# A fused attention and ternary feed-forward kernel on eight cores: input flips split over two blocks, first-value products spread over three units

**Profiler page.** How to read it: one execution, slowest core, us unless ns; L and a number is a source line. 1 busy time by engine, 2 the same in 40 slices (tenths; PEclk the granted TensorE clock), 3 DMA queues, 4 the chain that set the end, 5 groups by cost and what they waited for, 6 DMA issues and landing times.

```text
span 4301.6 us, 82106 instructions; the slowest of 8 cores (4293.8 to 4301.7 us)
## 1 busy us (share of the span) xinstructions
PE 4121.5 (96%) x28322; PEld 2056.7 (48%) x28322; DVE 2444.7 (57%) x5877; ACT 2091.2 (49%) x2782; POOL 282.0 (7%) x198
## 2 busy tenths in 40 slices
PE   5999999999997799999999999999999999999998
PEld 2555455455454344444444444444444444444444
DVE  3666666666655455555555555555555555555554
ACT  3777677677665243443434344443443434344343
POOL 2012112122221000000000000000000000000000
PEclk9999999999998899999999999999999999999999
DMA  9444554445421400000000000000000000000000
GB/s 207 154 153 156 160 160 156 159 154 171 156 92 51 137 16 20 18 16 23 16 23 16 16 23 16 23 16 16 22 16 23 16 23 16 16 23 16 23 11 20
DMA packets 117085, 273.74 MB, mean 64 GB/s; under 512 B 10188, under 2 KB 51148, under 8 KB 116688
## 3 DMA queue, kind: packets, MB, share of 16 engines
q1 hardware_dynamic: 108368, 260.10, 18.7%
q0 software_dynamic: 8320, 8.39, 1.4%
HBM read 213.93 MB, written 62.91 MB: 64 GB/s over the span
## 4 chain that ended last, share of the span: by engine, by line
PE 94%; DVE 2%; ACT 2%; issue 1%; POOL 1%; DMA 0%; DVEq 0%; POOLq 0%; ACTq 0%; SPq 0%
PE PA L867 20%; PE W L311 11%; PE PC L838 10%; PE PE L845 10%; PE PF L845 10%; PE PD L838 10%; PE W L339 5%; PE W L327 5%; PE PB L818 3%; PE S L196 2%; PE AV L225 2%; PE W L234 2%; ACT xqT L1000 1%; PE W L273 1%; PE AV L221 1%
## 5 line engine op out<-in xcount | busy, mean ns | idle before, releaser
L867 PE MATMUL PA<-wd_sb,hqT 128*128 128x512 fp8e4 x4096 | 967.8, 379 | 3.0 <-ACT d_sb L1020 1.8
L867 PEld LDWEIGHTS PA<-wd_sb,hqT 128*128 128x128 bf16 x4096 | 379.1, 98 | 366.1 <-issue 3.3
L1041 ACT ACTIVATE hqT<-PB,cm 128x512 bf16<-128x512 f32 x512 | 349.4, 682 | 364.4 <-PE PB L818 361.4
L1029 ACT ACTIVATE gs_sb<-PD,czero,statsC 128x512 bf16<-128x512 f32 x256 | 198.9, 777 | 654.6 <-PE PD L838 650.3
L838 PE MATMUL PC<-wg_sb,xqT 128*128 128x512 fp8e4 x2048 | 485.7, 380 | 2.5 <-ACT xqT L1000 2.5
L845 PE MATMUL PF<-wu_sb,xqT 128*128 128x512 fp8e4 x2048 | 483.9, 379 | 1.7 <-DVE Hb L974 1.7
L845 PE MATMUL PE<-wu_sb,xqT 128*128 128x512 fp8e4 x2048 | 485.2, 380 | 0.0
L838 PE MATMUL PD<-wg_sb,xqT 128*128 128x512 fp8e4 x2048 | 483.9, 379 | 0.0
L1029 ACT ACTIVATE gs_sb<-PC,czero,statsC 128x512 bf16<-128x512 f32 x256 | 198.9, 777 | 579.8 <-PE PC L838 579.7
L974 DVE SCALAR_TENSOR_TENSOR Hb<-gs_sb,statsC,PF 128x512 bf16<-128x512 bf16 x256 | 190.7, 745 | 492.5 <-PE PF L845 492.5
L974 DVE SCALAR_TENSOR_TENSOR Hb<-gs_sb,statsC,PE 128x512 bf16<-128x512 bf16 x256 | 191.3, 747 | 475.6 <-PE PE L845 456.4
(11 more groups left out here) (145 smaller groups left out, 4721.1 us busy)
## 6 DMA issues: line engine op xcount, KB each, us to landing
xt<-x SPq DMA_DIRECT2D x64, 512.0 KB, 7.1
wld<-wg SPq DMA_DIRECT2D x64, 512.0 KB, 4.2
xr<-x SPq DMA_DIRECT2D x64, 512.0 KB, 7.7
wld<-wu SPq DMA_DIRECT2D x64, 512.0 KB, 4.0
wld<-wd SPq DMA_DIRECT2D x64, 512.0 KB, 3.9
y<-out_sb SPq DMA_DIRECT2D x64, 512.0 KB, 2.9
x1t<-x1d SPq DMA_DIRECT2D x64, 256.0 KB, 3.2
x1d<-x1s SPq DMA_DIRECT2D x60, 256.0 KB, 5.4
```

The source lines that it names most:

```text
L867: mm = t_.matmul(ps["PA"][:, 512 * hf:512 * (hf + 1)], h.hqT[c % 4][:, 128 * j:128 * (j + 1)], h.wd_sb[:, H * ic + 512 * hf:H * ic + 512 * ...
L1029: s_.activation(h.gs_sb[b % 2][:], h.gate_ps[b % 2], AF.Silu, scale=h.statsC[t % 4][:, 17:18], bias=h.czero[:]).then_inc(sem["silu"], 1)
L1041: s_.activation(h.hqT[c % 4][:], ps["PB"][:, 512 * (u % 2):512 * (u % 2) + 512], AF.Identity, bias=h.cm1536[:]).then_inc(sem["flip_e"], 1)
```

**Old kernel.**

| | us |
|---|---|
| time, median of 3 runs | 4302.85 (4302.1 to 4304.74) |
| the profiled execution, its own time | 4304.18 |
| its span on the core shown in the page | 4301.6 |
| TensorE (PE) busy in it | 4121.5 (96%) |
| VectorE (DVE) busy | 2444.7 (57%) |
| ScalarE (ACT) busy | 2091.2 (49%) |
| PE's share of the chain that ended last | 94% |

**Computes.**

```python
x = L0_attn_x                                   # (32, 2048, 1024)
x = x + _layernorm(_L0_attn_ref(_layernorm(x), Wq, Wk, Wv, Wo))
x = x + _layernorm(_L0_ffn_ref(_layernorm(x), w_gate, w_up, w_down))

# attention: 16 heads of 64, mask |i - j| <= 128, or i == 0, or j == 0
attn = softmax(where(mask, q @ k.T * 64 ** -0.5, -inf)); out = (attn @ v) @ Wo.T

# feed-forward: 1024 -> 4096 -> 1024
gate = silu(_bitlinear(x, w_gate)); up = _bitlinear(x, w_up)
return _bitlinear(gate * up, w_down)
# _bitlinear: rows rounded to 127 steps of their largest value, weights to -1, 0, 1 times a mean
```

**Modification.** Two things are moved; no work is added or left out. In the feed-forward layer the first input group of the next tile is flipped in block 5 and the second in block 6, each between that block's gate and up product, and ScalarE evicts one of them in each of the two blocks. In the attention's second slot of a sequence the three value fills are made in units 0, 2 and 3 (one in each), and VectorE's three mask products follow in the same units; K0bd is still copied in unit 0.

```diff
@@ Plan.unit
-            if is_tile(T) and T % NT == 1:
-                for c in range(3):
-                    self.take("vb", T // NT, c)
+        if u != 1 and is_tile(T) and T % NT == 1:
+            self.take("vb", T // NT, max(u - 1, 0))
@@ tensor_a
-            if u == 0 and is_tile(T) and T % NT == 1:
-                s = T // NT
+            if u != 1 and is_tile(T) and T % NT == 1:
+                s, c = T // NT, max(u - 1, 0)
                 evicted(("v", NT * s, 0))
                 evicted(("v", NT * s, 1))
-                for c in range(3):
-                    n = fill["vb", s, c]
...
+                n = fill["vb", s, c]
+                w = min(512, VW - 512 * c)
+                o = VW * (NT * s % 8) + 512 * c
+                take(n)
+                t_.matmul(bank(h, n)[:, 0:w], h.row0[:], h.Vt[:, o:o + w], start=True,
+                          stop=True).then_inc(sem["fill"], 1)
@@ vector_a
-        for c in range(3):
-            w = min(512, VW - 512 * c)
-            ps, empty = filled(("vb", s, c))
...
+    def first_values(s, c):
+        w = min(512, VW - 512 * c)
+        ps, empty = filled(("vb", s, c))
+        if s > 0:
+            v.wait_ge(sem["valued"], 4 * NT * s)
+        v.tensor_tensor(h.V0bd[:, 512 * c:512 * c + w], ps[:, 0:w],
+                        h.blocks[:, 512 * c:512 * c + w], ALU.mult).then_inc(empty, 1)
...
+            if u != 1 and is_tile(T) and T % NT == 1:
+                first_values(T // NT, max(u - 1, 0))
@@ flip_order
-        if icb == 5 and t + 1 < NTILE:
-            order += [("x", t + 1, 0), ("x", t + 1, 1)]
+        if icb in (5, 6) and t + 1 < NTILE:
+            order += [("x", t + 1, icb - 5)]
@@ tensor_b
+    def flip_x(t, grp):
+        t_.wait_ge(sem["uact"], 2 * t + grp + 1)
+        flip(("x", t, grp), h.uact[t % 2][:, 512 * grp:512 * (grp + 1)])
...
             mm.then_inc(sem["gate_f"], 1)
+            if icb in (5, 6) and t + 1 < NTILE:
+                flip_x(t + 1, icb - 5)
             if b >= 2:
                 t_.wait_ge(sem["hprod"], b - 1)
...
             mm.then_inc(sem["up_f"], 1)
-            if icb == 5 and t + 1 < NTILE:
-                flip_x(t + 1)
@@ scalar_b
-        if icb == 5 and t + 1 < NTILE:
-            evict_x(t + 1)
+        if icb in (5, 6) and t + 1 < NTILE:
+            evict_x(t + 1, icb - 5)
```

More of the change, by code:

```diff
@@ L820, in flip @@
         mm.then_inc(sem["flip_f"], 1)
[L822 to L827, removed]
+    def flip_x(t, grp):
+        t_.wait_ge(sem["uact"], 2 * t + grp + 1)
+        flip(("x", t, grp), h.uact[t % 2][:, 512 * grp:512 * (grp + 1)])
+    flip_x(0, 0)
+    flip_x(0, 1)
     for b in range(NBLK + LAG_D):
@@ L994, in scalar_b, with evict_x @@
     attention_done(s_, h)
[L996 to L1002, removed]
+    def evict_x(t, grp):
+        u = use["x", t, grp]
+        s_.wait_ge(sem["flip_f"], u + 1)
+        s_.activation(h.xqT[t % 2][:, 512 * grp:512 * (grp + 1)],
+                      ps["PB"][:, 512 * (u % 2):512 * (u % 2) + 512], AF.Identity,
+                      bias=h.cm1536[:]).then_inc(sem["flip_e"], 1)
     def round_h(t, part):
@@ L1010, in round_h @@
                       bias=h.b1536[:]).then_inc(sem["uh"], 1)
-    evict_x(0)
+    evict_x(0, 0)
+    evict_x(0, 1)
     for b in range(NBLK + LAG_D + 1):
```

**After the run.** Change in run time: -1.6%.

| | before | after |
|---|---|---|
| time, median of 4 runs, us | 4303.8 | 4234.39 |
| ratio to before, 95% interval | | 0.9839 (0.9819 to 0.9858) |
| span of the core shown | 4301.6 | 4232.7 |
| PE busy in it | 4121.5 (96%) | 4105.8 (97%) |
| span, mean of the 8 cores | 4297.8 | 4226.9 |

The kernel became 69.4 us, 1.6%, faster. In one of the four runs of the kernel after (4286.81 us; the other three took 4233.68 to 4234.58) and in the profiled executions of the two kernels with one half of the change alone, one die ran at a lower clock (in these executions 0.81 over long stretches) and was slower, so rows of such an execution are read on the other die.

The account below looks back on a forecast made before the run. TensorE was taken to bound the kernel at both places, busy 96% of the span. Feed-forward 55 us plus attention 14 us gave 69 us, so 4302.9 - 69 = 4234 us, range 4226 to 4247.

Parts of the forecast that it names:

- Both of its mechanisms: Feed-forward: hidden flip's wait for ScalarE's eviction goes, 55 us; attention: wait after three value fills goes, net 14 us.
- The main cause: Feed-forward block 5: hidden flip waits 0.7 us for ScalarE's eviction; 0.87 us should go in each of 63 tiles, 55 us.
- two reasons at once: Feed-forward: each flip finds its half evicted a block earlier, and ScalarE has the whole up product for the eviction.
- The extra flips' price: Feed-forward block 5: four more flips cost only 0.22 us (0.61 against 0.39), so eight cost 0.44.
- The attention, gross: Attention's second slots: wait after the three value fills and half clock behind it, together about 6 us per slot.
- the term of 2.3 us for the half clock: Attention: half clock behind the 4.07 us wait loses about 2.3 us per slot, the matmuls behind included.
- The attention, given back: Attention: new waits on VectorE in unit 1 and for banks in units 2 and 3 cost 2.5 us per slot.
- The reason given, VectorE's order of work in unit 0: Attention: VectorE still copies K0bd and makes one product ahead of its mask and the normalized output flipped in unit 1.
- Net the prediction had 14 us: Attention: net gain of 3.5 us per second slot, four times, 14 us.
- The range: Whole kernel, 4226 to 4247 us: from no new attention waits to attention giving nothing and a few us lost in feed-forward.
- The other side: Feed-forward: granted clock sinks 3% over 2,870 us, 86 us lost against 69 gained, 4320 us; slower given 0.01.

**Why the prediction was right.**

The prediction of 4234 us (4226 to 4247) met 4234.39 us. Both of its mechanisms are borne out, and several of its sizes are off by a little and cancel; a hit within 1 us is luck, as the runs of the kernel before alone lie 2.8 us apart (4302.1 to 4304.87). A flip is a group of four transposing matmuls that writes one half of PSUM tile PB, from where ScalarE evicts it; a hidden flip is that of hidden values. A second slot is the second tile position of a sequence in the attention; it has four units, 0 to 3, and there is one in each of the four sequences of a core. The steps of the prediction, one by one:

**The main cause: a ring of two PSUM halves asked for a third time in a row.** The prediction said that the hidden flip of block 5 waits for ScalarE to evict the flip before the last, and that this wait with its drained pipeline costs 0.87 us a tile in 63 tiles, 55 us. The mechanism and the 0.87 us are right. In the kernel before, core 1, the wait stands in this row:

```profile
2028.61 0.38 PE L818 MATMUL PB<-I,uh 128*128 128x128 f16 x4 [0.71 <-ACT xqT L1000]
```

The change removed the 43.9 us of recorded waits, and two neighbouring blocks, the one with the third flip among them, went from 12.13 to 11.26 us. With this half of the change alone the kernel took 4249.06 us, 54.0 less. The cost is more than the wait row says: 0.71 us stood in the row, 0.87 us came off, as the tail of the last matmul before the pause and the pause are both in the distance between starts. Multiplying the row would have given 43.9 us, a fifth too little. The count of 63 is one too many: the first tile's block 5 comes before the first hidden flip (hidden flips start nine blocks in), so it has no third flip, and the trace lists 62 waits on every core. 62 times 0.87 us is 53.9 us, which is what was measured.

**The wait went for want of adjacency, not for a certain place.** The prediction gave two reasons at once, each half evicted a block earlier and a whole up product to evict under. The runs part them. With the groups in two blocks but directly ahead of the hidden flip the kernel took 4248.76 and 4249.49 us. With both groups still in block 5 but ahead of the up product it took 4248.41 us. Each reason is enough alone.

**The extra flips' price.** The prediction took 0.22 us for four flips from the difference of two row lengths (0.61 and 0.39 us). It holds between two fp8 products too: the trace after, core 1, shows 0.22 us from the flip's start at 1956.29 to the up product's at 1956.51. The Trainium skill, TensorE: Matmul & The Clock Gate, section Back-to-back issue gap, gives the isolated distance of two matmuls as N / 2.4 + 2.5 ns, about 56 ns at 128 columns and 216 ns at 512, and for a running stream of weight loads and matmuls about 81 and 131 ns. The stream here has a weight load for each matmul, and its trace shows the isolated distances, 0.22 us for four and 1.73 us for eight, and not those of the stream; the measurement decides.

**The attention, gross.** The prediction put 6 us per second slot on the three value fills: the wait and the half clock behind it. On core 1 unit 0 of the four slots went from 10.6, 11.4, 11.4 and 11.8 us to 4.6, 4.5, 4.5 and 4.5, on average 6.8 us less. In the mean of the eight cores it is 6.2 us, and it comes apart into 3.7 us of wait for V0bd, 1.9 us lost by the half clock (2.5 on core 1) and 0.6 us that the two other value fills, now in units 2 and 3, took ahead of that wait, with a short wait for a bank. So the term of 2.3 us for the half clock fits core 1, where it was read, and is too high for the mean of the cores, and the 0.6 us was left out; the two errors cancel. The half clock is in the granted clock, by windows of core 1 before (us, busy time and count of PE, PEld, DVE, ACT, POOL; then clock, DMA share and GB/s):

```profile
1109.00:1114.00 5.00, 4.82 (x38) 2.14 (x38) 1.81 (x5) 2.26 (x4) 0.00 (x0) 1.00 0.98 298
1114.20:1118.30 4.10, 0.08 (x1) 0.00 (x0) 3.85 (x10) 1.69 (x3) 0.00 (x0) 0.78 0.30 89
1118.35:1122.00 3.65, 3.65 (x13) 1.45 (x14) 1.15 (x3) 0.00 (x0) 0.00 (x0) 0.50 0.00 0
```

TensorE stood idle, the granted clock fell from 1.00 (2.4 GHz) to 0.50 (1.2 GHz), and the eight matmuls that followed took 3.57 us where they take 1.89 at full clock.

**The attention, given back.** The prediction put 2.5 us per slot on new waits. On core 1 unit 1 grew from 4.92 us to 5.1, 6.6, 6.6 and 8.5, and unit 2 from 4.9 to 5.7 or 5.8: 2.6 us on average, and 2.3 us in the mean of the eight cores. The waits that carry it are of 1.7 to 1.9 us for AO (the normalized output) in unit 1 of the last three sequences and of 0.4 to 0.5 us for V0bd's bank in unit 2; about 0.2 us of unit 2's growth is no wait but the value fill itself, which was in unit 0 before. The reason given, VectorE's order of work in unit 0, is what the timeline shows (statistics, K0bd, V0bd, mask, then AO), but no run moved one of these pieces, so their single shares are argued and not shown. Net the prediction had 14 us. The four slots gave 15.8 us in the mean of the cores, and with the attention half alone the kernel took 4288.62 us, 14.4 less.

**What it did not foresee.** It took the half clock of the old wait as gone for good. On two of the eight cores the clock fell again behind the new wait of 1.9 us, 1.65 us lost there. Core 1, the slowest of the profiled execution, is one of the two.

**The range.** It is narrower than its own words. With no new waits in the attention the sum is 55 + 24 = 79 us, which gives 4224 us and not 4226, and an attention that gives nothing leaves 4248 us, or more with a few us lost in the other layer, and not 4247.

**The other side.** The strongest way to a slower kernel was a granted clock 3% lower in a feed-forward layer without pauses. It did not come: the windows from 1485 to 3485 us, in which TensorE of core 1 now shows no idle time, have a granted clock of 1.00, as they have on the other seven cores:

```profile
1485.00:2485.00 1000.00, 1000.00 (x5311) 481.22 (x5310) 571.41 (x1470) 421.07 (x526) 0.00 (x0) 1.00 0.05 18
2485.00:3485.00 1000.00, 1000.00 (x5313) 481.21 (x5312) 570.56 (x1463) 421.11 (x526) 0.00 (x0) 1.00 0.06 19
```

**What to carry to other kernels.**

Where two buffers are used in turn, count the uses that stand back to back: the third one pays an eviction, and it pays each time round (54 us of 4303 here). Here it was enough to put one longer product (1.73 us, against 0.69 us for an eviction), or a block border, between the second and the third, and doing both brought nothing more. Price such a wait by the distance between starts with and without it (0.87 us) and not by the wait's own row (0.71 us), and where an engine catches up after a removed wait, look at once for the next thing in the other engine's order that it will stand for: on core 1, 2.6 of the 6.8 us a slot came back so, the greater part as the wait for AO.

**What the runs showed of the hardware.**

The same pause costs different cores a different clock. In the kernel before, TensorE waits 2.77 us for V0bd in the first sequence on all eight cores. The eight matmuls behind it took 1.89 us on cores 3, 4, 6 and 7, 2.31 us on core 2, 3.21 us on core 5 and 3.57 us on cores 0 and 1:

```profile
123.47 1.89 PE L311 MATMUL W<-xhT,wqT 128*128 128x512 bf16 x8 [2.77 <-DVE V0bd L461]
...
123.55 2.31 PE L311 MATMUL W<-xhT,wqT 128*128 128x512 bf16 x8 [2.77 <-DVE V0bd L461]
```

These are core 3 and core 2 of the kernel before. On core 2 the clock fell while they ran, and the next eight took 2.96 us. In the kernel after, the wait of 1.94 us in the last sequence was followed by 3.51 us on core 1, 3.3 us on core 4 and 1.89 us on the other six; core 2:

```profile
1103.87 0.61 PE L233 MATMUL W<-Ib,AO 128*128 128x128 bf16 x8 [1.94 <-DVE AO L425]
1104.36 1.89 PE L309 MATMUL W<-xhT,wqT 128*128 128x512 bf16 x8
```

So what a pause of 2 to 3 us costs in clock is a spread and not a number. All 24 waits of 4.07 us on the eight cores were followed by a slowed product, 2.91 to 3.57 us. Behind the wait of 1.66 us for AO in the second slots of the second and third sequences of the kernel after (16 waits on the eight cores), and behind all 62 pauses of 0.7 us on each core in the feed-forward layer of the kernel before, the products took 1.89 us. The Trainium skill, TensorE: Matmul & The Clock Gate, section What's actually happening, says that the clock has two levels, half and full, and that the hardware watches TensorE's activity on a count of its own which does not start with the kernel. The traces of the kernels before and after agree with the two levels: the granted clock is 0.50 or 1.00 on all their cores, and nothing between. That equal pauses at nearly equal times ended differently on different cores fits such a count, but no run here shows that it is the cause.
